# First loads of an attention and expert block: weights split and reordered, early table load, more warming matmuls

**Trace summary.** One profiled execution on the slowest core, in us unless ns is written; L12 is line 12 of the kernel. 1 busy time (PEld: TensorE's weight loads), 2 busy tenths in 40 slices (PEclk: granted clock), 3 DMA queues, 4 the chain that ended last, 5 costly groups with the idle time before them and its releaser, 6 DMA issues.

```text
span 250.6 us, 8450 instructions; the slowest of 8 cores (246.1 to 250.6 us)
## 1 busy us (share of the span) xinstructions
PE 231.8 (93%) x3049; PEld 169.6 (68%) x3049; DVE 179.5 (72%) x317; ACT 151.2 (60%) x230; POOL 170.1 (68%) x136
## 2 busy tenths in 40 slices
PE   6389979899999999999999999999998699899995
PEld 6244426566666665675676557788998578889995
DVE  2758785858988878978888789765669379673333
ACT  0639766547666676765856756667553276577672
POOL 5646596969949687496784978895326146776562
PEclk9959999999999999999999999999999799999999
DMA  5823548704603803620610430000000000000000
GB/s 143 229 85 77 138 100 174 249 8 106 172 0 70 208 5 100 161 98 5 162 30 4 112 80 3 0 5 0 3 4 3 1 4 3 0 4 25 3 0 24
DMA packets 9975, 16.26 MB, mean 65 GB/s; under 512 B 1864, under 2 KB 5456, under 8 KB 9936
## 3 DMA queue, kind: packets, MB, share of 16 engines
q1 hardware_dynamic: 8960, 15.08, 23.2%
q10 hardware_dynamic: 976, 0.65, 1.2%
HBM read 7.06 MB, written 0.26 MB: 29 GB/s over the span
## 4 chain that ended last, share of the span: by engine, by line
PE 72%; DVE 10%; issue 6%; DMA 4%; ACT 3%; SPq 2%; POOL 2%; DVEq 1%; ACTq 0%; POOLq 0%
PE psum L524 10%; PE psum L520 9%; PE psum L484 9%; PE psum L561 5%; PE psum L559 5%; PE psum L563 5%; PE psum L730 2%; DMA xb<-x 2%; PE psum L732 2%; PE psum L731 2%; PE psum L711 2%; PE psum L708 2%; PE psum L707 2%; PE psum L449 2%; PE psum L452 2%
## 5 line engine op out<-in xcount | busy, mean ns | idle before, releaser
L1002 POOL TENSOR_TENSOR probs_lo<-probs 128x1024 f16<-128x1024 f32 x48 | 97.0, 2028 | 40.4 <-ACT probs L869 40.1
L1094 DVE TENSOR_REDUCE mcol<-psum 128x1 f32<-128x1024 f32 x64 | 77.1, 1219 | 14.9 <-PE psum L484 14.3
L869 ACT ACTIVATE probs<-psum 128x1024 f32<-128x1024 f32 x64 | 65.5, 1024 | 29.6 <-PE psum L520 27.1
L559 PE MATMUL psum<-v_ext,probs 128*128 128x65 f16 x512 | 54.2, 193 | 0.9 <-issue 0.9
L561 PE MATMUL psum<-v_ext,probs 128*128 128x64 f16 x512 | 54.1, 195 | 0.0
L563 PE MATMUL psum<-v_ext,probs_lo 128*128 128x65 f16 x512 | 54.0, 192 | 0.0
L559 PEld LDWEIGHTS psum<-v_ext,probs 128*128 128x128 bf16 x512 | 48.0, 97 | 6.8 <-issue 1.3
L561 PEld LDWEIGHTS psum<-v_ext,probs 128*128 128x128 bf16 x512 | 47.9, 98 | 5.4
L563 PEld LDWEIGHTS psum<-v_ext,probs_lo 128*128 128x128 f16 x512 | 47.8, 99 | 0.0
L1017 POOL TENSOR_TENSOR h_lo<-h 128x256 f16<-128x256 f32 x48 | 29.5, 626 | 15.8 <-ACT h L903 15.0
L524 PE MATMUL psum<-q_both,k_stack 128*128 128x512 f16 (+1 forms) x160 | 38.1, 336 | 0.8 <-DVE mcol L1094 0.7
(11 more groups left out here) (116 smaller groups left out, 435.8 us busy)
## 6 DMA issues: line engine op xcount, KB each, us to landing
stage<-late SPq DMA_DIRECT2D x9, 512.0 KB, 5.7
k_stack<-k_nat SPq DMA_DIRECT2D x28, 128.0 KB, 2.4
k_one<-k_nat SPq DMA_DIRECT2D x14, 128.0 KB, 2.6
q_both<-q_nat SPq DMA_DIRECT2D x14, 128.0 KB, 3.1
stage<-w_rest SPq DMA_DIRECT2D x3, 384.0 KB, 11.5
q_both<-q_nat SPq DMA_DIRECT2D x14, 64.0 KB, 2.1
xb<-x SPq DMA_DIRECT2D x2, 256.0 KB, 4.9
stage<-w_first ACTq DMA_DIRECT2D x1, 384.0 KB, 6.8
```

The lines of the kernel that those rows point to most:

```text
L559: pe.matmul(o, ph, v[:, 0:HEAD + 1], start=(kt == 0 and t == 0), stop=False, skip_group_check=True)
L869: nc.scalar.activation(probs[:, g % RING, :], unit_banks(("scores", g)).rearrange("p a b -> p (a b)"), ACT.Exp, scale=SCALE).then_inc(s_ex ...
L1002: nc.gpsimd.tensor_tensor(probs_lo[:, g % RING, :], p, high_half(p), ALU.subtract).then_inc(s_lop, 1)
L1094: nc.vector.reduce_max(mcol[:, pair % 2, h, t:t + 1], unit_banks(("max", m)), AX.XY).then_inc(s_red, 1)
```

**Old kernel.**

| what | value |
|---|---|
| time, median of 3 (lowest, highest) | 250.75 us (250.21, 251.64) |
| span of the profiled execution, slowest core | 250.6 us |
| spans of the 8 cores | 246.1 to 250.6 us |
| busy: PE, DVE, POOL, ACT | 93%, 72%, 68%, 60% |

**Reference program.**

```python
def attn(x, Wq, bq, Wk, bk, Wv, bv, Wo, bo, gamma, beta):    # 16 heads of 64, width 128
    q = einsum('bsd,dhk->bshk', x, Wq) + bq                  # k and v alike
    scores = einsum('bqhk,bshk->bhqs', q, k) * scale
    ctx = einsum('bhqs,bshk->bqhk', softmax(scores), v)
    y = x + einsum('bqhk,hkd->bqd', ctx, Wo) + bo
    return layernorm(y, eps=1e-3) * gamma + beta

def ffn(x, W1, b1, W2, b2, Wr, br):                          # 8 experts, 128 -> 512 -> 128
    route = softmax(x @ Wr + br), the two largest kept and normalised to sum 1
    h = relu(einsum('bsd,edh->ebsh', x, W1) + b1)
    return einsum('bse,ebsd->bsd', route, einsum('ebsh,ehd->ebsd', h, W2) + b2)

x = x + attn(layernorm(x), ...)                              # x is 4 x 1024 x 128, float32
x = x + ffn(layernorm(x), ...)
```

**Patch.** The first weights come in three transfers in place of one: the key and query columns of the first pair (128 KB) on ScalarE's queue, beside x on SyncE's, and the key and query columns of the second pair and the value columns of both (256 KB) behind x. The bias rows, the router's weights and b2 go from ScalarE's queue to the end of SyncE's first loads. ScalarE does a copy of a small constant tile first of all, so that its table is loaded there. The conversions to the high half of the columns in the second and third transfer wait for these, and skip the first pair's key and query columns; the conversion of the rest of the key weights is moved behind the two conversions of x. On GpSimd the two roots and the two first weight lows alternate (root 0, low 0, root 1, low 1); before, both roots came first. TensorE does 20 warming matmuls for 17, and three more behind the first four transposes and two more behind the second four. The computed values are the same.

```diff
--- before.py
+++ after.py
@@ -168,7 +168,8 @@
 
 
 LATE_STEP = {min(4 + 6 * i, 50): i for i in range(LATE)}
-WARM, WARM_FIRST_ROW = 17, 3
+WARM, WARM_FIRST_ROW = 20, 3
+WARM_BETWEEN = 3, 2
 HLAG = 6
 HBUF = 8
 SLOTS = 2 * UNITS
@@ -253,7 +254,8 @@
 
 
         s_x = [sem(f"x_loaded{i}") for i in range(2)]
-        s_w0 = sem("first_weights_loaded")
+        s_w0, s_w0r = sem("pair0_kq_weights_loaded"), sem("other_first_weights_loaded")
+        s_table = sem("act_table_used")
         s_w1 = [sem(f"rest_of_{n}_weights_loaded") for n in "kqv"]
         s_cols, s_small = sem("bias_cols_loaded"), sem("small_loaded")
         s_late = [sem(f"late_loaded{i}") for i in range(SLOTS_STAGE)]
@@ -345,6 +347,10 @@
         def ctx_queries(pair, half):
             return slice(0, QUERIES) if pair < SPLIT else slice(HALF * half, HALF * (half + 1))
 
+        def first_columns(n):
+
+            return slice(0 if n == WHICH["v"] else P, WF)
+
         def pair0_twice(n):
 
             return stage[:, n, 0:P].rearrange("p (h k) -> p h k", h=2).unsqueeze(2).to_broadcast([P, 2, 2, HEAD])
@@ -363,6 +369,8 @@
         def sync_program(sp):
             for i in range(2):
                 sp.dma_start(xb[:, QT * i:QT * (i + 1), :], dram["x"][:, QT * i:QT * (i + 1), :]).then_inc(s_x[i], 16)
+            sp.dma_start(stage[:, 0:2, P:WF], dram["w_first"][:, 0:2, P:WF]).then_inc(s_w0r, 16)
+            sp.dma_start(stage[:, 2, 0:WF], dram["w_first"][:, 2, :]).then_inc(s_w0r, 16)
             for n in range(3):
                 sp.dma_start(stage[:, n, WF:HK], dram["w_rest"][:, n, :]).then_inc(s_w1[n], 16)
 
@@ -370,6 +378,9 @@
                 sp.dma_start(stage[:, (3 + i) % SLOTS_STAGE, :], dram["late"][i]).then_inc(s_late[(3 + i) % SLOTS_STAGE], 16)
 
             load_late(0)
+            sp.dma_start(rows[:], dram["rows"].to_broadcast([P, ROWS])).then_inc(s_small, 16)
+            sp.dma_start(wr_sb[:], dram["wr"]).then_inc(s_small, 16)
+            sp.dma_start(b2_sb[:], dram["b2"]).then_inc(s_small, 16)
 
             def place_k(pair):
 
@@ -469,6 +480,7 @@
                 for t in range(QT):
                     ins = pe.transpose(psum[:, i, t * P:(t + 1) * P], xn[:, QT * i + t, :], ident[:])
                 ins.then_inc(s_xT, 1)
+                keep_warm(WARM_BETWEEN[i])
 
             def max_tile(m):
                 pair, h, t = m // 8, m // 4 % 2, m % 4
@@ -756,19 +768,17 @@
 
 
         def scalar_program(act):
-            act.dma_start(stage[:, 0:3, 0:WF], dram["w_first"]).then_inc(s_w0, 16)
+            act.dma_start(stage[:, 0:2, 0:P], dram["w_first"][:, 0:2, 0:P]).then_inc(s_w0, 16)
             act.dma_start(cols[:], dram["cols"]).then_inc(s_cols, 16)
-            act.dma_start(rows[:], dram["rows"].to_broadcast([P, ROWS])).then_inc(s_small, 16)
-            act.dma_start(wr_sb[:], dram["wr"]).then_inc(s_small, 16)
-            act.dma_start(b2_sb[:], dram["b2"]).then_inc(s_small, 16)
+            act.wait_ge(s_half, 1)
+            nc.scalar.activation(rt[:, 0, :], neg_half[:], ACT.Copy).then_inc(s_table, 1)
 
             def weights_twice_high(n):
                 nc.scalar.activation(w0_hi[:, n, :, :, :], pair0_twice(n), ACT.Copy).then_inc(s_w0h, 1)
 
             def weights_high(part, n):
-                c = slice(0, WF) if part == 0 else slice(WF, HK)
-                if part == 1:
-                    act.wait_ge(s_w1[n], 16)
+                c = first_columns(n) if part == 0 else slice(WF, HK)
+                act.wait_ge(*((s_w0r, 32) if part == 0 else (s_w1[n], 16)))
                 nc.scalar.activation(w_hi[:, n, c], stage[:, n, c], ACT.Copy).then_inc(s_wh, 1)
 
             def x_high(i):
@@ -840,9 +850,9 @@
             weights_twice_high(1)
             for n in range(3):
                 weights_high(0, n)
-            weights_high(1, 0)
             x_high(0)
             x_high(1)
+            weights_high(1, 0)
             act.wait_ge(s_cols, 16)
             for i in range(10):
                 projection_high(FIRST[i])
@@ -928,7 +938,8 @@
                 nc.gpsimd.memset(k_one[HEAD:HEAD + 1, b, :, :].rearrange("p h k -> p (h k)").bitcast(F32),
                                  two_ones).then_inc(s_ones, 1)
             pool.wait_ge(s_ones, STACKS)
-            for i in range(2):
+
+            def first_root(i):
                 pool.wait_ge(s_var, i + 1)
                 tt = slice(QT * i, QT * (i + 1))
                 nc.gpsimd.tensor_tensor(rstd[:, tt], var_eps[:, tt], neg_half[:, tt], ALU.pow).then_inc(s_rstd, 1)
@@ -959,7 +970,9 @@
                 nc.gpsimd.tensor_tensor(nat[:, 1, o:o + 512], chunk32(k), nat[:, 0, o:o + 512],
                                         ALU.subtract).then_inc(s_plp, 1)
 
+            first_root(0)
             weights_twice_low(0)
+            first_root(1)
             weights_twice_low(1)
             for n in range(3):
                 weights_low(0, n, 1 + n)
```

**Predicted.** It took the first 20 us chain, from x landing to the first projections, as limiting: 1.0 + 2.3 - 0.67 - 0.2 = 2.4, with VectorE relief about 2.9 us saved, giving 247.8 us, range 246.2 to 249.9.

**Effect.** New time over old: 0.989, so faster.

The kernel after takes 248.64 us (median of 6, 247.44 to 249.06), the kernel before 251.53 us in the same runs (median of 6, 250.21 to 252.51). The ratio is 0.989 with a 95% interval of 0.986 to 0.992, which on 250.75 us is 2.7 us saved (1.9 to 3.4).

The account below looks back on a forecast made before the run.

Parts of the forecast that it names:

- Sum and sign: Whole kernel: 1.0 + 2.3 - 0.67 - 0.2 = 2.4, plus VectorE relief, about 2.9 us saved; chance of faster 0.81.
- its two large terms: First 20 us: second half of x lands 1.0 us earlier, and a held TensorE clock passes on about 2.3 us.
- The other side that it named: Start: clock falls anyway, matmuls cost 1.3 us, conversion 0.83, x no earlier; 252.3 us; chance of slower 0.05.
- The second half of x comes 1.0 us earlier: Load of x: 256 KB of weights moved behind it; estimated 1.2 us earlier at 215 GB/s, counted as 1.0.
- Warming matmuls bring back the clock, 2.3 us: First projections: filled TensorE gaps hold the clock, up to 2.9 us back, about 2.3 passed on through ScalarE.
- The two matmuls behind the second transposes cost 0.67 us: TensorE before the first projection: two added warming matmuls delay it by 0.67 us.
- The prediction's price of a warming matmul: TensorE warming: 5.70 us / 17 = 0.34 us each; six more fill 2 us of the gaps.
- the 0.2 predicted: ScalarE before the first projection's reading: the moved 0.83 us key-weight conversion mostly fits in TensorE's three matmuls, costing 0.2.
- The early table load is not on this chain: ScalarE's start: the table load was behind the weights, off the chain from x to first projections; no gain counted.
- Some relief on VectorE: VectorE at the start: GpSimd's weight lows start earlier, raising the summed gain from 2.4 to about 2.9 us.

**Why the time was right and half of its reasons were not.**

Two terms are used below. The "second statistics" are VectorE's statistics of the second half of x, which it takes before it normalises the first half, so all that follows waits for them; their start tells when that half could be used. A core "lost the clock" if its granted TensorE clock fell below 1.00 between 11 and 16 us; each count is from one profiled execution.

**The main cause.** The reordered first loads save the time. They bring the second half of x to VectorE 1.5 us earlier, and five of eight cores then keep TensorE's clock without any added matmul. The new loads alone took 248.95 us, 0.990 of before; the whole change 248.64 us, 0.989; everything of the change but the loads 250.38 us, 0.996. The earlier x itself, and not the clock, carries most of it: the kernel with the old loads (added warming and all the rest kept) and the one with the new loads and no added warming both lost the clock on three cores, and the second had its second half of x 1.2 us earlier and took 1.8 us less.

| what the kernel had | us | ratio to before (95%) | second statistics, median core | cores that lost the clock |
|---|---|---|---|---|
| before | 251.3 to 251.5 | 1 | 8.04 us | 8 |
| added warming alone | 250.34 | 0.996 (0.994 to 0.999) | 7.84 us | 5 |
| all but the new loads | 250.38 | 0.996 (0.994 to 0.999) | 7.88 us | 3 |
| new loads alone | 248.95 | 0.990 (0.984 to 0.996) | 6.74 us | 3 |
| all but the added warming | 248.58 | 0.989 (0.986 to 0.993) | 6.67 us | 3 |
| the change | 248.64 | 0.989 (0.986 to 0.992) | 6.51 us | 1 |
| the change, warming 24, 5 and 0 | 247.51 | 0.985 (0.979 to 0.991) | 6.46 us | 0 |

**Sum and sign: right, and with some luck.** The prediction was 247.8 us, 2.9 us less than before, and 2.7 us (1.9 to 3.4) were measured. Of its two large terms one was too small and the other too large, and the errors cancelled. The other side that it named, with the clock lost all the same and nothing gained, was given as 252.3 us; its own terms, 1.3 and 0.83 us on top of 250.75, add up to 252.9. No kernel here came out slower than before.

**"The second half of x comes 1.0 us earlier": right, and too small.** It was 1.5 us in the median of the cores, 8.04 to 6.51 us. On five of the eight cores the second statistics now start 1.57 or 1.58 us behind the first (6.09 and 7.66 us on the slowest), right when VectorE is through with the first half's variance. There the transfer of the second half has dropped off the path, and the first half's landing and VectorE's own work set it. The estimate from bytes over 215 GB/s had counted only the 256 KB of weights; the bias rows, 196 KB as written on chip, went from beside x to far behind it too. Which of the two moves counts for how much was not tried.

**"Warming matmuls bring back the clock, 2.3 us": the step that failed.** The mechanism exists. In one execution of the kernel without added warming, a core that fell to the 1.2 GHz level (granted clock 0.50 from 13 to 16 us) took 23.4 us from second statistics to second softmax exponential, one that stayed at 2.4 GHz 21.2 us; the two others that fell took 22.1 and 23.7. So a core can lose about what the prediction said. But the kernel got only about 0.9 us of it: that is what the added warming brought with the old loads, where it left five cores at the lower clock. With the loads already reordered it showed nothing, 248.58 us without it and 248.64 us with it (ratios 0.9892 and 0.9893, each to within 0.4%), because earlier x shortens TensorE's idle stretches by itself: before the first transposes from 2.68 to 1.15 us in the median core with the new loads alone, before the second from 2.08 to 1.59. The added warming and the new loads save partly the same clock, so the two terms are not simply added. This last point is indicated and not proven: the two gains measured alone, 0.4% and 1.0%, add to 1.4%, the upper end of the interval of the change.

**The slowest core was left out.** The metric takes the slowest of eight. In the profiled execution of the change seven cores kept the clock, but core 0 got its first half of x at 6.09 us (the others at 3.88 to 5.27), idled 2.27 us before its transposes, lost the clock, and set the span at 247.4 us where the next core took 245.7. That is nearly the slowest span of the kernel without added warming, 247.0 us with three cores at the lower clock. With 24 warming matmuls ahead, five between and none behind, no core lost it and the kernel took 247.51 us. Over all executions its slowest core stands 0.8 us above the median core, that of the change 1.8 us, and the median cores of the two are equal at 245.1 us: what more warming gives, it gives to the slowest core.

**"The two matmuls behind the second transposes cost 0.67 us": wrong on cores that keep the clock.** They put the first projection back by 0.45 us there, and by 0.85 us on the core at the lower clock. The prediction's price of a warming matmul, 0.34 us, was 5.70 us of them over 17, a mean over two paces: on core 4 before, 6 records of `ident` matmuls fall in the microsecond from 4 us and 11 in the one from 6 us. So a matmul is about 0.22 us at the faster pace and about 0.43 at the slower, and six added ones fill less than the 2 us that were counted. Moreover, ScalarE's first reading of a projection comes 1.95 us behind the transposes with or without the two, since the conversion moved in front of it is the later one. With the conversion put back ahead of x, that distance is 1.38 us. So the conversion costs 0.57 us and not the 0.2 predicted; it hides the matmuls, and both together cost 0.57 us where 0.87 had been counted. On the one core at the lower clock the matmuls do stand in the way: 1.06 us of PE, and ScalarE waits 0.78 us for the first projection.

**"The early table load is not on this chain": agrees.** In the kernel with the new loads alone, ScalarE loaded its table at 5.57 us on core 3 and was done with the first weights at 9.09, before the first transposes at 9.64. Table load, the order of roots and lows and the moved conversion together show no gain beyond the intervals: 248.95 us without them, 248.58 us with them.

**"Some relief on VectorE": there, for another reason.** The normalisation of the second half took 2.50 us before and 2.01 after, and 2.02 in the kernel with the new loads but the old order of roots and lows; so the order is not what does it. What those two share is that GpSimd's next subtractions are 128 columns wide in place of 256. The Trainium skill, in "SBUF — State Buffer", section "Who interferes with whom", says that VectorE and GpSimd share a pair of ports, that it is held exclusively, and that VectorE's tensor_scalar can be an operation that takes it. The trace fits: the first half's four instructions took 1.11 us before, with only the root on GpSimd, and the second half's four of the same shape 2.50 us beside its subtractions. On core 3 before, where GpSimd was idle for the first 0.5 us of them, they took 1.87 us. No run took GpSimd's work away, so this is read from the traces and not tested.

**What stays open.** In every kernel here three to six of the cores show a second fall of the clock between 190 and 200 us, where attention gives way to the experts (six before, four after), and nothing in the change aims at it. Nor was it tried which of the moved loads matters most.

**What to carry to other kernels.**

At a start where one input feeds a long chain, put beside it in the queues only what the chain needs at once: here that was worth 1.0% and the added warming, alone, 0.4%. Two cures for one lost clock need not add up; ask what remains of the second once the first is in. And on several cores judge a clock by the worst core and by how often it happens, for a cure that works on seven of eight can leave the time where it was.

**What the runs showed of the hardware.**

How long TensorE idles did not by itself tell whether the clock fell. In the kernel with warming alone core 0 kept 1.00 through idle stretches of 1.80 and 1.49 us; in the change without the matmuls behind the second transposes core 2 had only 1.52 us before the first transposes and fell on the way to the second, 0.93 us of idle time. TensorE's timeline, first of the one and then of the other:

```profile
1.91 7.35 PE L464 MATMUL psum<-ident 128*128 128x128 f32 x40 [1.91 <-POOL ident L923]
11.05 0.63 PE L471 MATMUL psum<-ident,xn 128*128 128x128 f32 x4 [1.80 <-DVE xn L1052]
11.52 0.83 PE L464 MATMUL psum<-ident 128*128 128x128 f32 x6
13.84 0.63 PE L471 MATMUL psum<-ident,xn 128*128 128x128 f32 x4 [1.49 <-DVE xn L1052]
```

```profile
1.91 6.04 PE L474 MATMUL psum<-ident 128*128 128x128 f32 x40 [1.91 <-POOL ident L931]
9.47 0.63 PE L481 MATMUL psum<-ident,xn 128*128 128x128 f32 x4 [1.52 <-DVE xn L1063]
9.93 0.83 PE L474 MATMUL psum<-ident 128*128 128x128 f32 x6
11.70 1.08 PE L481 MATMUL psum<-ident,xn 128*128 128x128 f32 x4 [0.93 <-DVE xn L1063]
```

The same 40 records of warming took 7.35 us on the one and 6.04 on the other. Their pace doubles on the way, at a moment of its own on each core, while the granted clock column reads 1.00 over the whole of it: 7 records in the microsecond from 6 us and 12 in the one from 8 us on the first core, 8 from 4 us and 12 from 5 us on the second. In one execution of the change this moment lies between 4.8 and 8.0 us on the eight cores, read from the spacing of the records (0.21 us, then 0.11). The Trainium skill says in "TensorE: Matmul & The Clock Gate", section "What's actually happening", that the point at which the clock changes varies from run to run; these cores agree with that.

That moment goes with what comes later. In the change and in the kernel with the added warming alone, the six cores that lost the clock had sped up between 5.0 and 6.1 us; of the ten that kept it, nine sped up at 6.9 us or later and one at 4.8. No run moved the start of the warming alone, so this is a pattern in the traces and not a shown cause.

The cores also don't get their loads alike: in one execution of the change the first half of x was there at 3.88 us on the earliest core and at 6.09 us on the latest, a spread of 2.2 us that is nearly as large as the whole gain.
